# One projection for the first group, filler matmuls, a tiled transpose of the shift's parts, and rings of 4 + 3 banks

## The diff under test

- The first group's 32 columns of queries and of keys, for both halves of the tokens, are projected by four matmuls into one 128x512 bank (`bank[1]`), split once, and stored part by part. Until now the first four full blocks were projected, split and stored for it. The four full blocks are still projected and split, for the other groups. All loads of the first half are issued by the SyncE queue, and the four loads of the lambda vectors come behind them.
- Five full blocks instead of seven are split by ScalarE and VectorE together; eleven instead of nine by ScalarE and GpSimd. The projections use a ring of four banks, not five, and value projections alternate with the last seven of queries and keys, one after every second unit of maxima.
- TensorE gets matmuls whose results are not read: `keep_busy` (float32) before the fifth to ninth projection and after the ninth, `keep_shape` (16-bit, four column tiles of 32) after each unit of maxima between the last projection and the first scores.
- The shift's 64 used rows are transposed as two 16-bit matmuls with 32 output rows each instead of one 128x128 transpose, and `plan()` no longer counts it as a change of the array's shape.
- Ring A has 4 banks (was 3), ring B 3 (was 4). The lambda sums move from the shift of group 0 into the maxima of group 1.

```diff
-NRING = 3
-NRING_B = 4
+NRING = 4
+NRING_B = 3
...
-N_EARLY_QK = 7
+N_EARLY_QK = 5
 N_PROJ = N_QK + TT
-PROJ_BANKS = 5
+PROJ_BANKS = 4
 PROJ_FIRST = 9
-PROJ_SLOTS = [[i] for i in range(PROJ_FIRST, N_QK)] + [[i, i + 1] for i in range(N_QK, N_PROJ, 2)]
+PROJ_EVERY = 2
+PROJ_ORDER = list(range(PROJ_FIRST)) + [i + d for i in range(PROJ_FIRST, N_QK) for d in (0, N_QK - PROJ_FIRST)] + list(range(2 * N_QK - PROJ_FIRST, N_PROJ))
...
-        if (kind in ("out", "shift")) != (shape == "full"):
+        if (kind == "out") != (shape == "full"):
...
+        group_sb = a_b[:, 2 * nq:2 * nq + 3 * BANK].rearrange("p (r n) -> p r n", r=3)
...
-        m_parts = sb("m_parts", [P, 4, MAPS * NT], BF16)
+        m_parts = sb("m_parts", [P, 2, MAPS * NT], BF16)
...
-        ring_a, ring_b, pv = bank[0:3], bank[3:7], bank[7]
+        ring_a, ring_b, pv = bank[0:4], bank[4:7], bank[7]
...
+        def proj_bank(i):
+
+            return bank[NRING + PROJ_ORDER.index(i) % PROJ_BANKS]
...
+            def store_first(r):
+
+                sp.dma_start(first_dram[r].rearrange("q h f n -> (q h f) n"), group_sb[:, r, :]).then_inc(s_first[r], 16)
...
-            for u in range(N_FIRST_QK):
-                sp.wait_ge(s_lo, u + 1)
-                store_first(u)
+            for r, done in enumerate((s_hi, s_mid, s_lo)):
+                sp.wait_ge(done, 1)
+                store_first(r)
             sp.wait_ge(s_pool_const, 1)
-            sp.wait_ge(s_first[0], 32)
+            for r in range(2):
+                sp.wait_ge(s_first[r], 16)
+                sp.dma_start(*first_q_rows(0, r)).then_inc(s_half[0], 16)
+            sp.wait_ge(s_first[2], 16)
             for r in range(3):
-                sp.dma_start(*first_q_rows(0, r)).then_inc(s_half[0], 16)
-            sp.wait_ge(s_first[1], 32)
+                sp.dma_start(*first_k_rows(0, r)).then_inc(s_half[0], 16)
+            sp.dma_start(*first_q_rows(0, 2)).then_inc(s_half[0], 16)
             for r in range(3):
                 sp.dma_start(*first_q_rows(1, r)).then_inc(s_half[1], 16)
                 sp.dma_start(*first_k_rows(1, r)).then_inc(s_half[1], 16)
+            for m, v in enumerate((lq1, lk1, lq2, lk2)):
+                sp.dma_start(lvec[:, m, :, :].rearrange("p h d -> p (h d)"),
+                             v.rearrange("(a h) d -> a (h d)", a=1).partition_broadcast(P)).then_inc(s_lam, 16)
             for u in range(N_EARLY_QK):
-                sp.wait_ge(s_lo, u + 1)
+                sp.wait_ge(s_lo, u + 2)
                 store(u)
...
-            def mid(u):
-                act.wait_ge(s_rest, u + 1)
-                nc.scalar.activation(part_sb[u][:, 1, :], rest[:, u % 2, :], ACT.Copy).then_inc(s_mid, 1)
-
-            for u in range(N_EARLY_QK):
-                act.wait_ge(s_proj, u + 1)
-                nc.scalar.activation(part_sb[u][:, 0, :], bank[3 + u % PROJ_BANKS][:, :], ACT.Copy).then_inc(s_hi, 1)
-                if u >= 1:
-                    mid(u - 1)
-                if u == N_FIRST_QK:
-                    act.wait_ge(s_pool_const, 1)
-                    act.wait_ge(s_first[0], 32)
-                    for r in range(3):
-                        nc.scalar.dma_start(*first_k_rows(0, r)).then_inc(s_half[0], 16)
-            mid(N_EARLY_QK - 1)
+            def early(k):
+
+                return (group_sb, bank[1]) if k == 0 else (part_sb[k - 1], proj_bank(k - 1))
+
+            def mid(k):
+                act.wait_ge(s_rest, k + 1)
+                nc.scalar.activation(early(k)[0][:, 1, :], rest[:, k % 2, :], ACT.Copy).then_inc(s_mid, 1)
+
+            for k in range(1 + N_EARLY_QK):
+                if k:
+                    act.wait_ge(s_proj, k)
+                else:
+                    act.wait_ge(s_gproj, 1)
+                nc.scalar.activation(early(k)[0][:, 0, :], early(k)[1][:, :], ACT.Copy).then_inc(s_hi, 1)
+                if k >= 1:
+                    mid(k - 1)
+            mid(N_EARLY_QK)
...
-            for t in range(TT):
-                act.wait_ge(s_vproj, t + 1)
-                b, i = t // NT, t % NT
-                nc.scalar.activation(v_all[:, b * GB:(b + 1) * GB, :, i, :],
-                                     bank[3 + (N_QK + t) % PROJ_BANKS][:, 0:2 * DH * H].rearrange("p (g h d) -> p g h d", g=GB, h=2),
-                                     ACT.Copy).then_inc(s_vcopy, 1)
-            act.wait_ge(s_nlam, 2)
-            nc.scalar.activation(lexp[:, :, :], lsum[:, :, :], ACT.Exp).then_inc(s_lexp, 1)
+            for t in range(N_QK - PROJ_FIRST, TT):
+                copy_values(t)
...
-                nc.vector.tensor_copy(mT[:, :], ring_a[idx % NRING][:, :].bitcast(BF16)[0:2 * MAPS * NT, 0:P]).then_inc(s_afree, 1)
+                nc.vector.tensor_copy(mT[:, :], ring_a[idx % NRING][0:2 * MAPS * NT, 0:P]).then_inc(s_afree, 1)
...
-                        if g == 0:
-                            weigh_vectors()
                     else:
                         take_max(g, what, idx % NRING).then_inc(s_afree, 1)
+                        if g == 1 and what == MAX_ITEMS[1][12]:
+                            weigh_vectors()
...
+            def keep_busy(cols, dst=bank[0]):
+
+                nc.tensor.matmul(dst[:, 0:cols], wq[:, 0:P], xT[:, 0:cols], start=True, stop=True)
+
+            def keep_shape():
+
+                for j in range(COLS):
+                    nc.tensor.matmul(pv[32 * j:32 * (j + 1), :], identb[:, 32 * j:32 * (j + 1)],
+                                     identb[:, :].unsqueeze(1).broadcast_to([P, BANK // P, P]), start=True, stop=True)
+
             pe.wait_ge(s_x, 16 * 2)
-            projection(0)
-            pe.wait_ge(s_wk, 16)
-            projection(1)
-            pe.wait_ge(s_xrest, 16)
-            for i in range(2, PROJ_FIRST - 1):
+            for j, w in enumerate((wq, wk)):
+                if w is wk:
+                    pe.wait_ge(s_wk, 16)
+                for h in range(2):
+                    if (w, h) == (wq, 1):
+                        pe.wait_ge(s_xrest, 16)
+                    last = nc.tensor.matmul(bank[1][64 * j + 32 * h:64 * j + 32 * (h + 1), :], w[:, 0:MAPS * DH],
+                                            xT[:, h * BANK:(h + 1) * BANK], start=True, stop=True)
+            last.then_inc(s_gproj, 1)
+            for i in range(PROJ_BANKS):
+                projection(i)
+            for i in range(PROJ_BANKS, PROJ_FIRST - 1):
+                keep_busy(PIECE)
                 projection(i)
             pe.wait_ge(s_x2, 16 * 2)
+            keep_busy(PIECE)
             projection(PROJ_FIRST - 1)
+            keep_busy(BANK)
...
-                nc.tensor.transpose(ring_a[idx % NRING][:, :].bitcast(BF16)[:, 0:P],
-                                    m_parts[:, :, :].rearrange("p r n -> p (r n)"), identb[:, :]).then_inc(s_afill, 1)
+                for r in range(2):
+                    last = nc.tensor.matmul(ring_a[idx % NRING][MAPS * NT * r:MAPS * NT * (r + 1), 0:P], m_parts[:, r, :], identb[:, :],
+                                            start=True, stop=True)
+                last.then_inc(s_afill, 1)
...
-                    if a_idx % 5 in (1, 3) and slots:
-                        for i in slots.pop(0):
-                            projection(i)
+                    if to_project:
+                        if g or a_idx % PROJ_EVERY == 0:
+                            projection(to_project.pop(0))
+                    elif b_idx == 0:
+                        pe.wait_ge(s_vcopy, TT)
+                        keep_shape()
```

More of the change, by code:

```diff
@@ L1 @@
-import itertools
 from contextlib import ExitStack
@@ L396, in build @@
     parts_dram = nc.dram_tensor("parts", (2, 3, G * MAPS * DH, N), BF16).ap()
-    first_dram = nc.dram_tensor("first", (2, 3, 2, MAPS * DH, BANK), BF16).ap()
+    first_dram = nc.dram_tensor("first", (3, 2, 2, MAPS * DH, BANK), BF16).ap()
     ctx = ExitStack()
@@ L521, in build @@
         s_warm = sem("s_warm")
-        s_first = [sem(f"s_first{h}") for h in range(2)]
+        s_first = [sem(f"s_first{r}") for r in range(3)]
         s_half = [sem(f"s_half{h}") for h in range(2)]
@@ L531, in build @@
         s_proj = sem("s_proj")
+        s_gproj = sem("s_gproj")
         s_hi = sem("s_hi")
@@ L604, in first_q_rows @@
         def first_q_rows(h, r):
-            rows, at, width, part = slice(3 * r * DH, 3 * (r + 1) * DH), h * MAPS * BANK, MAPS * BANK, 2 * MAPS * DH * BANK
+            rows, at, width, part = slice(3 * r * DH, 3 * (r + 1) * DH), h * MAPS * BANK, MAPS * BANK, 4 * MAPS * DH * BANK
             src = bass.AP(first_dram.tensor, r * part + h * DH * width, [[width, DH], [0, 3], [1, width]])
@@ L610, in first_k_rows @@
         def first_k_rows(h, r):
-            rows, at, width, part = slice(3 * r * DH, 3 * (r + 1) * DH), h * MAPS * BANK, MAPS * BANK, 2 * MAPS * DH * BANK
-            src = bass.AP(first_dram.tensor, 3 * part + h * DH * width, [[width, DH], [part, 3], [1, width]])
```

(48 more changed lines are left out.)

## What the kernel has to compute

```python
Q, K, V = (proj(Wq), proj(Wk), proj(Wv))          # (b, 16 heads, n, 16)
Q1, Q2 = split(Q); K1, K2 = split(K)
A1 = where(causal, Q1 @ K1.T * scaling, -inf)
A2 = where(causal, Q2 @ K2.T * scaling, -inf)
attn = softmax(A1) - lam * softmax(A2)
O = attn @ V;  O = O / rms(O) * rms_scale * (1 - LAMBDA_INIT)
x = layernorm(x + Oc @ Wo.T)
x = layernorm(x + ffn(x))      # each token goes to one of 8 experts, gelu(x @ W1[e]) @ W2[e]
```

## Baseline

| | |
|---|---|
| time, median of 3 (lowest to highest) | 612.94 us (610.71 to 621.97) |
| profiled execution, its own time / span | 610.52 us / 608.8 us |
| busy: TensorE, VectorE, ScalarE, GpSimd | 96%, 85%, 68%, 25% |
| mean granted TensorE clock | 0.971 |
| last matmul of the nine first projections ends, first maxima begin | about 14.3 us, 20.27 us |
| shift of group 0 on TensorE; first scores | 54.3 us; 60.0 us |
| shift of group 15 on TensorE | 437.6 us |

### Profiler output for the unedited kernel

One profiled execution on the slowest core, in us unless ns is written; L12 is line 12 of the kernel. 1 busy time (PEld: TensorE's weight loads), 2 busy tenths in 40 slices (PEclk: granted clock), 3 DMA queues, 4 the chain that ended last, 5 costly groups with the idle time before them and its releaser, 6 DMA issues.

```text
span 608.8 us, 22710 instructions
## 1 busy us (share of the span) xinstructions
PE 584.4 (96%) x9477; PEld 338.4 (56%) x9477; DVE 514.5 (85%) x1857; ACT 411.3 (68%) x812; POOL 155.0 (25%) x241
## 2 busy tenths in 40 slices
PE   8698999999999999999999999999989999999995
PEld 4233465455565555555555555555555564359994
DVE  4579799998989999899999999999967634788997
ACT  4662759788797977979779797797976657650000
POOL 4580113314333242332423334233333100000000
PEclk9587799999999999999999999999999999999998
DMA  5781721202012020220202202010000000000010
GB/s 145 242 284 54 221 81 60 75 10 82 24 61 70 15 82 21 64 74 11 83 22 62 78 8 82 25 59 4 4 2 2 2 0 1 1 1 2 18 36 17
DMA packets 18566, 33.22 MB, mean 55 GB/s; under 512 B 3728, under 2 KB 14608, under 8 KB 16304
## 3 DMA queue, kind: packets, MB, share of 16 engines
q1 hardware_dynamic: 18224, 31.35, 16.8%
q10 hardware_dynamic: 240, 0.43, 0.2%
HBM read 24.17 MB, written 7.34 MB: 52 GB/s over the span
## 4 chain that ended last, share of the span: by engine, by line
PE 84%; DVE 11%; ACT 2%; issue 1%; ACTq 0%; DMA 0%; POOL 0%; DVEq 0%; POOLq 0%
PE bank L1239 22%; PE bank L1259 21%; PE bank L1286 20%; PE bank L1373 8%; PE bank L1389 4%; DVE o_all L1187 4%; PE bank L1269 2%; PE bank L1211 2%; PE bank L1312 1%; PE bank L1215 1%; ACT arena L853 1%; DVE x_tok L1057 1%; DVE m_raw L951 1%; DVE stats L1048 1%; PE bank L1220 1%
## 5 line engine op out<-in xcount | busy, mean ns | idle before, releaser
L853 ACT ACTIVATE arena<-bank 128x512 f32<-128x512 f32 (+1 forms) x608 | 307.5, 600 | 72.5 <-PE bank L1259 68.8
L947 DVE CUSTOM_DVE_ANT_0 rest<-bank,causal 128x512 bf16<-128x512 f32 (+3 forms) x512 | 218.8, 486 | 16.0 <-PE bank L1239 15.6
L1239 PE MATMUL bank<-arena 72*32 72x512 bf16 (+3 forms) x3072 | 220.1, 334 | 7.7 <-DVE identb L920 6.5
L1259 PE MATMUL bank<-arena 74*32 74x512 bf16 (+3 forms) x3072 | 205.1, 330 | 0.3
L1286 PE MATMUL bank<-arena 128*32 128x256 f32 (+2 forms) x2304 | 177.1, 381 | 1.9 <-POOL arena L775 1.8
L951 DVE TENSOR_REDUCE m_raw<-bank 128x1 f32<-128x512 f32 x256 | 163.5, 679 | 7.0 <-PE bank L1239 6.9
L775 POOL TENSOR_SCALAR_AFFINE_SELECT arena<-arena 128x512 f32<-128x512 f32 x128 | 80.9, 638 | 294.5 <-ACT arena L853 294.5
L1239 PEld LDWEIGHTS bank<-arena 72*32 72x32 bf16 x3072 | 79.5, 96 | 96.8 <-DVE m_raw L947 27.9
L1259 PEld LDWEIGHTS bank<-arena 74*32 74x32 bf16 x3072 | 77.0, 97 | 55.1 <-ACT arena L853 17.8
L1286 PEld LDWEIGHTS bank<-arena 128*32 128x32 f32 x2304 | 68.9, 110 | 38.4 <-issue 4.9
L1389 PE MATMUL bank<-w,arena 128*128 128x128 f32 x512 | 58.0, 276 | 1.9 <-DVE o_all L1187 1.9
(11 more groups left out here) (134 smaller groups left out, 341.2 us busy)
## 6 DMA issues: line engine op xcount, KB each, us to landing
arena<-parts SPq DMA_DIRECT2D x90, 192.0 KB
parts<-arena SPq DMA_DIRECT2D x12, 384.0 KB, 5.1
parts<-arena SPq DMA_DIRECT2D x4, 288.0 KB, 4.1
w<-in_W SPq DMA_DIRECT2D x1, 1024.0 KB, 6.4
arena<-first SPq DMA_DIRECT2D x9, 96.0 KB
out<-o_all SPq DMA_DIRECT2D x3, 256.0 KB, 2.3
xT<-in_XT SPq DMA_DIRECT2D x2, 256.0 KB, 3.7
xT<-in_XT SPq DMA_DIRECT2D x1, 512.0 KB, 3.6
```

The lines of the kernel that those rows point to most:

```text
L853: nc.scalar.activation(probs[tile % NSLOT][:, c0:c1, 0:z - a], ring_b[idx % NRING_B][:, 0:(c1 - c0) * (z - a)].rearrange("p (c n) -> p c n ...
L947: last = nc.vector.tensor_tensor_reduce(out=summed[:, slot, here], in0=src[:, here], in1=causal[:, BANK - w:BANK], scale=1.0, scalar=-3.0e ...
L1239: last = nc.tensor.matmul(ring_a[idx % NRING][32 * j:32 * (j + 1), at:at + z - a], operand(q_op, first_q, g, ROWS, c, i * P + 32 * j, i * ...
L1259: last = nc.tensor.matmul(ring_b[idx % NRING_B][32 * j:32 * (j + 1), at:at + z - a], operand(k_op, first_k, g, SROWS, c, s * P + 32 * j, s ...
```

## Measured

Faster: a run takes 2.8% less time than it did.

| | before | changed |
|---|---|---|
| time, median (lowest to highest) | 612.2 us (610.71 to 621.97) | 594.62 us (593.04 to 595.51) |
| span of the profiled execution | 608.8 us | 593.6 us |
| mean granted TensorE clock there | 0.971 | 0.993 |
| ratio, with its 95% interval | | 0.9718 (0.9681 to 0.9755) |

The kernel is faster by 2.8%. The forecast was 600 us in a range of 594 to 607 us, so the measured time lies only 0.6 us inside its lower end. An execution more than 1.5% above the fastest of its kernel is called slow: the medians in this document include such executions, the ratios leave them out.

The account below looks back on a forecast made before the run. The prediction took TensorE to bound the kernel almost everywhere. It summed 612.9 - 8 - 3.5 - 1.5 + 1 = 600.9 us, said 600 us by counting a little of the earlier loads, and gave a range of 594 to 607 us.

Parts of the forecast that it names:

- The maxima start where they did, at about 20 us: Front: nine projections at 1.06 us a pair plus fillers last until about 20 us; first maxima start then, at full clock.
- 14 us at half clock hold 7 us of work, and VectorE had 9 us of idle time, so it can follow: Front, 20 to 34 us: at full clock VectorE keeps up, so shift 0 comes about 8 us earlier.
- GpSimd's two more blocks: GpSimd's two further blocks, counted with the three-bank score ring against the gains; the sum adds 1 us.
- The fillers of the front keep TensorE going: Front: nine projections and about 3 us of fillers from about 7 us on keep TensorE going until about 20 us.
- The 16-bit fillers prevent the second stretch at half clock, worth 3.5 us: About 56 to 69 us: half clock cost 6 us; VectorE had only about 3 us idle, so 3.5 us gained.
- A shift without a change of shape returns perhaps 0.1 us a group, 1.5 us in all: Steady part: the shift without a shape change returns perhaps 0.1 us of a 25.55 us group, 1.5 us over 16.
- The three-bank score ring costs 1 us in all: Steady part: with ScalarE busy 82%, three score banks cause short waits, 1 us in all.
- the 0.9 us added for earlier loads: Front: a little gain counted for the earlier loads, taking the sum from 600.9 to 600 us.

## Looking back

### Why the prediction was right, and what it had wrong

**The main cause.** The largest part of the gain, 7.3 of the 15.2 us between the two spans, is that the row maxima of the first of the 16 groups take 26.5 us instead of 33.7 us, counted from their first matmul to the last step on VectorE. That needs two things at once: a granted clock that does not fall, and the new order of the late projections. In the new order value projections alternate with the last ones of queries and keys, one projection comes after every second unit of maxima, and ScalarE copies values between its work on the blocks. The two parts were put into the kernel before the change one by one and together, and each variant was traced once:

| kernel before the change, with | way of the first group's maxima | granted clock as it begins | last step of the 16th group's maxima | median of all executions |
|---|---|---|---|---|
| nothing added | 33.7 us | 0.50 | 437.2 us | 611.65 us |
| ten unread matmuls, so that TensorE does not rest | 32.8 us | 1.00 | 439.1 us | 614.05 us |
| the new order of the late projections | 32.3 us | 0.50 | 434.0 us | 607.62 us |
| both | 26.5 us | 1.00 | 427.4 us | 606.9 us |

For the way of the first group's maxima the two parts do not simply add up: alone they give 0.9 and 1.4 us, together 7.3 us. The way is 26.5 us in all six traces that have the new order, three value projections behind the shift and a clock of 1.00: the variant with both parts, the changed kernel and four variants of it.

With the clock low, TensorE's own work is the limit: from 30 to 34 us it was busy 4.00 of 4 us in the kernel before, at a clock of 0.50. With the clock restored, the next limit shows at once: GpSimd subtracts the parts of the late query and key blocks at 1.1 us an instruction, ScalarE copied the values only behind the last of them, and the value projections waited for those copies. TensorE stopped for 1.9 us at 38.4 us, and its clock then fell after all, from about 40 to 47 us. By an estimate from these numbers the stop and half of those 6.8 us make 5.3 of the 6.3 us between 32.8 and 26.5 us; the rest is a shorter wait before the first shift, 0.7 us instead of 1.6 us. Values that alternate with the blocks did not stand behind that chain. Order, pace and place of the copies were changed together, and which of them counts was not separated.

The trace with both parts is that of the quickest of ten executions. By the medians both parts (606.9 us) cannot be told from the order alone (607.62 us), so that the held clock adds to the order is shown in the traced execution and not in that variant's usual one. The changed kernel is 12 us quicker than that median and its four executions lie within 2.5 us of one another. Why it keeps its clock so steadily is not shown, and no run took the new order or the clock away from the changed kernel alone.

**"The maxima start where they did, at about 20 us".** They started at 18.1 us, 2.2 us earlier than before. The forecast priced all nine projections at 1.06 us from a row in which a projection stands between two maxima. Behind one another they took 0.86 us, and that is 1.8 us for nine, most of the miss. The early data made it possible, and only just: with the front's fillers left out TensorE waited for the first loads until 18.5 us.

**"14 us at half clock hold 7 us of work, and VectorE had 9 us of idle time, so it can follow".** The size came out, 7.3 us, but partly by luck: the forecast gave the new order of the projections no term, and without it the clock alone returned 0.9 us in the kernel before. The reasoning left out the third engine. Idle time of VectorE says that VectorE can follow; it says nothing about GpSimd and ScalarE, whose queue was the next limit. The forecast named GpSimd's two more blocks only as a cost. That work did cost nothing: in the changed kernel GpSimd began at 17.0 us instead of 20.4 us and was done at about 41.6 us instead of 43.7 us, with eleven blocks instead of nine.

**"The fillers of the front keep TensorE going".** They do, but they are not what holds the clock in the changed kernel. Without them the clock stayed at 1.00 over a wait of 1.9 us, and the kernel took 597.1 us against 594.62 us, with overlapping intervals of the ratios. The early data left so little to fill. In the kernel before, TensorE rested from 13.8 to 20.3 us. Six unread float32 matmuls put behind the ninth projection left a rest of 2.5 us, and there the clock fell to 0.50 at 23 us; ten left none, and the clock held until about 40 us.

The Trainium skill, in "TensorE: Matmul & The Clock Gate", section "What's actually happening", says that the throttled state is the default and that activity releases it. The rows agree in this: the clock was 0.50 (1.2 GHz) after the rests of 6.5 and 6.8 us and stayed 1.00 (2.4 GHz) until about 40 us where ten matmuls closed the rest.

**"The 16-bit fillers prevent the second stretch at half clock, worth 3.5 us".** The stretch went and the gain was 2.7 us, but the fillers had no part in it, so the number came near by luck: without them the kernel took 593.81 us, with the clock at 1.00. What keeps TensorE busy there are the three value projections left behind the shift. With these moved before the shift, and still no fillers, TensorE was busy 2.72 of 4 us, the clock fell to 0.50 at about 51 us and the distance between the last steps of the first two groups grew from 27.0 to 28.4 us. The new order alone, put into the kernel before, took that distance from 30.0 to 27.3 us.

**"A shift without a change of shape returns perhaps 0.1 us a group, 1.5 us in all".** The steady group fell by 0.30 us, from 25.27 to 24.97 us, and by 3.0 us over twelve groups. (The 25.55 us of the forecast are an average that includes the 30.0 us from the first group to the second.) With a single 128x128 transpose put back it was 25.16 us. So 0.19 us of the 0.30 us is the tiled transpose. It is not the instruction that is cheaper, 219 ns twice against 229 ns once; from the maxima before it to the scores behind it took 0.50 us with the one and 0.22 us with the other. With the old numbers of banks it was 25.03 us, which leaves at most 0.06 us to the rings. The rest is not attributed; the plan's order also changed, as it no longer counts the shift as a change of shape, and that was not tried alone.

The Trainium skill, in "TensorEngine Tiling (Array Packing)", section "Key Properties", says that a change of the tiling mode drains TensorE, while different tiles run side by side. The 0.50 against 0.22 us agrees. So do the projections, 0.86 us among themselves and 1.06 us between maxima.

**"The three-bank score ring costs 1 us in all".** With three and four banks as before the change, the way from group 3 to group 15 was 300.4 us against 300.2 us, so no cost shows in the steady part. That variant's four executions took 596.78 to 602.32 us, all above the 593.04 to 595.51 us of the changed kernel. If the new rings do anything to the time, they help; how much is open, since the intervals of the ratios overlap.

The 600 us were high by 5.4 us. Of these, 2.3 us are terms: the way to group 0's last step gave 9.5 us and not 8 us (1.5 us), the stretch to group 1 2.7 us and not 3.5 us (-0.8 us), the groups from 1 to 15 3.7 us and not 1.5 us (2.2 us), the rings no cost (1 us), the end was 0.7 us longer, and the 0.9 us added for earlier loads were in the 1.5 us already. Another 2.4 us lie between medians and profiled runs, since the medians differ by 17.6 us and the spans by 15.2 us, and 0.7 us in the median of before, 612.9 us and then 612.2 us.

### What to carry to other kernels

When a clock or an engine is given back its speed, ask which queue is next before counting the gain: here 6.3 us hung on the order of the projections and of ScalarE's copies of values, which stood behind a GpSimd chain in one in-order queue. Let work that frees banks alternate with work that waits for a slow engine, and leave some independent matmuls behind a serial step rather than finish them all before it. Fillers are worth little where real work can be placed; a filler that leaves part of a rest open can merely move the fall of the clock.

### What had not been expected of the hardware

A rest of 1.9 us in one kernel left the clock at 1.00, while a rest of 2.5 us in another was followed by 0.50 from 23 us on, when TensorE was already at work again. The length of the stop does not decide it alone: with ten fillers in the kernel before, a stop that was also 1.9 us long (38.4 to 40.3 us) was followed by 0.50 from about 40 us on. Once the clock had fallen it stayed low for 13.7 us of fully busy TensorE (22.8 to 36.5 us), and before the change from 17 to 34 us, 13.7 us of them at work.

Executions of one kernel also differ. With fillers and new order in the kernel before, ten executions had mean clocks from 0.984 to 0.997 and times from 600.78 to 608.49 us; with the new order alone 0.938 to 0.986 and 605.51 to 628.94 us; the four of the changed kernel stayed between 593.04 and 595.51 us. One place where the clock comes and goes lies far behind the stretches discussed here: five of the eleven traces show it at about 0.50 for 3 to 10 us somewhere between 456 and 484 us, among them the changed kernel's, and the other six do not.
